# A two-layer routed network: pooling and normalising shared out anew between VectorE and ScalarE, and other group sizes in the second layer

## What was changed

VectorE now squares two blocks of each quad, ScalarE the other two. The separate pass `normalise` is gone: ScalarE's `hidden_hi` multiplies each block by the reciprocal root as it writes the hi part, and VectorE's `hidden_lo` multiplies and subtracts in one operation; both now work block by block, on 128x128. Transposes alternate between banks 4 and 3, ScalarE copies the even quads out and VectorE the odd ones, and the router's products run one quad later. ScalarE's expert weight splits 2 to 15 stand behind this stage, with the routing's exponential ahead of the eighth. In layer 1 the groups hold 13, 11 and 8 blocks for 15, 10 and 7; by the formula of `TM` that makes 20, 18 and 16 tiles for 22, 18 and 14, 54 in both.

```diff
-SIZES = ((17, 15), (15, 10, 7))
+SIZES = ((17, 15), (13, 11, 8))
@@ TensorE
-                if q >= 1:
-                    pe.wait_ge(s_hT, q)
+                if q >= 2:
+                    pe.wait_ge(s_hT[q % 2], q // 2)
...
-                        mm = pe.transpose(bank16(4)[:, (k * QB + j) * P:(k * QB + j + 1) * P],
+                        mm = pe.transpose(bank16(4 - q % 2)[:, (k * QB + j) * P:(k * QB + j + 1) * P],
...
-                if q >= 1:
-                    logits(q - 1)
+                if q >= 2:
+                    logits(q - 2)
+            logits(NQ - 2)
             logits(NQ - 1)
@@ ScalarE
-                for j in range(QB):
+                for j in range(2, QB):
                     b = QB * q + j
                     ins = nc.scalar.activation(squares_out[:, j * D:j * D + D], pooled[:, b, :], ACT.Square,
                                                accum_out=ssq[:, b:b + 1])
...
-                act.wait_ge(s_h0, q + 1)
-                nc.scalar.copy(hl[:, QB * q:QB * q + QB, 0:D], pooled[:, QB * q:QB * q + QB, :]).then_inc(s_hhi, 1)
+                act.wait_ge(s_h0, 1)
+                for b in range(QB * q, QB * q + QB):
+                    ins = nc.scalar.mul(hl[:, b, 0:D], pooled[:, b, :], rr[:, b:b + 1])
+                ins.then_inc(s_hhi, 1)
...
             for q in range(NQ):
                 hidden_hi(q)
-                split0(q + 2)
-            route_act(0, 0)
-            for i in range(NQ + 2, E0):
+                if q >= 2 and q % 2 == 0:
+                    copy_hT(q - 2)
+            copy_hT(NQ - 2)
+            for i in range(2, E0):
+                if i == 8:
+                    route_act(0, 0)
                 split0(i)
@@ VectorE
+            def squares(q):
+
+                dve.wait_ge(s_pooled, q + 1)
+                for j in range(2):
+                    b = QB * q + j
+                    ins = v.scalar_tensor_tensor(squares_out[:, j * D:j * D + D], pooled[:, b, :], 1.0, pooled[:, b, :],
+                                                 ALU.mult, ALU.mult, accum_out=ssq[:, b:b + 1])
+                link(ins)
...
-            def normalise(q):
-                bs = slice(QB * q, QB * q + QB)
-                v.tensor_tensor(pooled[:, bs, :], pooled[:, bs, :],
-                                rr[:, bs].unsqueeze(2).broadcast_to([P, QB, D]), ALU.mult).then_inc(s_h0, 1)
...
-                v.tensor_tensor(hl[:, bs, D:2 * D], pooled[:, bs, :], hl[:, bs, 0:D],
-                                ALU.subtract).then_inc(s_hlo, 1)
+                for b in range(QB * q, QB * q + QB):
+                    ins = v.scalar_tensor_tensor(hl[:, b, D:2 * D], pooled[:, b, :], rr[:, b:b + 1], hl[:, b, 0:D],
+                                                 ALU.mult, ALU.subtract)
+                ins.then_inc(s_hlo, 1)
...
-            normalise(0)
-            normalise(1)
             for q in range(NQ):
                 hidden_lo(q)
-                if q + 2 < NQ:
-                    normalise(q + 2)
-                if q >= 1:
+                if q >= 2 and q % 2 == 0:
                     copy_hT(q - 1)
             copy_hT(NQ - 1)
             route(0, 0)
```

More of the change, by code:

```diff
@@ L272, in build @@
         s_pool = sem("s_pool"); s_pooled = sem("s_pooled"); s_ssq = sem("s_ssq"); s_sqrt = sem("s_sqrt")
-        s_h0 = sem("s_h0"); s_hhi = sem("s_hhi"); s_hlo = sem("s_hlo"); s_hTp = sem("s_hTp"); s_hT = sem("s_hT")
+        s_h0 = sem("s_h0"); s_hhi = sem("s_hhi"); s_hlo = sem("s_hlo"); s_hTp = sem("s_hTp"); s_hT = [sem("s_hT_even"), sem("s_hT_odd")]
         s_lg = [sem("s_lg0"), sem("s_lg1")]; s_diff = [sem("s_diff0"), sem("s_diff1")]
@@ L557, in logits @@
             def logits(q):
-                pe.wait_ge(s_hT, q + 1)
+                pe.wait_ge(s_hT[q % 2], q // 2 + 1)
                 for j in range(QB):
@@ L824, in hidden_hi, with copy_hT @@
             def hidden_hi(q):
-                act.wait_ge(s_h0, q + 1)
-                nc.scalar.copy(hl[:, QB * q:QB * q + QB, 0:D], pooled[:, QB * q:QB * q + QB, :]).then_inc(s_hhi, 1)
+                act.wait_ge(s_h0, 1)
+                for b in range(QB * q, QB * q + QB):
+                    ins = nc.scalar.mul(hl[:, b, 0:D], pooled[:, b, :], rr[:, b:b + 1])
+                ins.then_inc(s_hhi, 1)
+            def copy_hT(q):
+                act.wait_ge(s_hTp, q + 1)
+                nc.scalar.copy(hT[:, :, q * QB * P:(q + 1) * QB * P],
+                               bank16(4 - q % 2).rearrange("p (k t) -> p k t", k=2)).then_inc(s_hT[q % 2], 1)
             def split0(i):
@@ L1139, in copy_hT @@
                 v.tensor_copy(hT[:, :, q * QB * P:(q + 1) * QB * P],
-                              bank16(4).rearrange("p (k t) -> p k t", k=2)).then_inc(s_hT, 1)
+                              bank16(4 - q % 2).rearrange("p (k t) -> p k t", k=2)).then_inc(s_hT[q % 2], 1)
             def route(l, g):
@@ L1232, in rms_scale @@
                 dve.wait_ge(s_sqrt, 1)
-                link(v.reciprocal(rr[:, :], sq[:, :]))
-            def normalise(q):
-                bs = slice(QB * q, QB * q + QB)
-                v.tensor_tensor(pooled[:, bs, :], pooled[:, bs, :],
-                                rr[:, bs].unsqueeze(2).broadcast_to([P, QB, D]), ALU.mult).then_inc(s_h0, 1)
+                v.reciprocal(rr[:, :], sq[:, :]).then_inc(s_h0, 1)
+                dve.wait_ge(s_h0, 1)
             def hidden_lo(q):
-                bs = slice(QB * q, QB * q + QB)
                 dve.wait_ge(s_hhi, q + 1)
-                v.tensor_tensor(hl[:, bs, D:2 * D], pooled[:, bs, :], hl[:, bs, 0:D],
-                                ALU.subtract).then_inc(s_hlo, 1)
+                for b in range(QB * q, QB * q + QB):
+                    ins = v.scalar_tensor_tensor(hl[:, b, D:2 * D], pooled[:, b, :], rr[:, b:b + 1], hl[:, b, 0:D],
+                                                 ALU.mult, ALU.subtract)
+                ins.then_inc(s_hlo, 1)
             masks(4)
@@ L1249, in _ @@
             pool_divide(1)
+            squares(0)
             masks(5)
             pool_divide(2)
+            squares(1)
             masks(6)
             pool_divide(3)
+            squares(2)
             masks(7)
             pool_divide(4)
+            squares(3)
             late_constants()
@@ L1258, in _ @@
                 pool_divide(q)
+                squares(q - 1)
+            squares(NQ - 1)
             split0(0)
```

## What the kernel has to compute

```python
# layer 0: attention pooling of x (32 blocks of 128 rows, 128 wide), then 14 routed and 2 shared experts
p = softmax(where(mask, tanh(x @ W1 + b1) @ v, -1e30))
pooled = einsum('bjl,bld->bjd', p, x) / cnt
ms = mean(pooled * pooled, axis=-1)
h = pooled * rsqrt(ms + eps)                      # each expert has its own weight on h
x = x + top2(silu(h @ w1[e]) @ w2[e]) + shared    # top 2 of 14 by pooled @ router_w
# layer 1: one 128x128 matrix per block, then 8 routed experts
c = einsum('bti,bio->bto', x, W[cat]) + b[cat]
x = x + top2((silu(c @ gate_w[e] + gate_b) * (c @ up_w[e] + up_b)) @ down_w[e] + down_b)
```

## The kernel as it stood

| | |
|---|---|
| time, median of 3 (lowest to highest) | 494.94 us (494.23 to 496.18) |
| profiled execution: its time, and its span | 495.85 us, 494.0 us |
| busy: PE, DVE, ACT, POOL | 358.7, 382.6, 277.4, 277.6 us |
| first routing starts (DVE, L1156) | 70.36 us |
| layer 1: first scatter, last scatter of the first group | 291.31, 329.36 us |
| layer 1: first tile's rows on TensorE | 333.15 us |
| layer 1: two later loads of rows, two tiles apart | 350.59, 355.22 us |
| layer 1: first gather of groups 0 and 1 | 396.90, 442.39 us |
| layer 1: last gather starts | 483.54 us |

### Profiler output for the unedited kernel

The page is one execution under the profiler, slowest core; times in us unless marked ns, Lnnn a source line. Parts: engine busy times, 40 slices in busy tenths (PEclk is TensorE's granted clock), DMA queues, the critical chain, the costliest instruction groups (busy, mean ns, idle before and its releaser), DMA issues.

```text
span 494.0 us, 12648 instructions
## 1 busy us (share of the span) xinstructions
PE 358.7 (73%) x4128; PEld 299.1 (61%) x4128; DVE 382.6 (77%) x988; ACT 277.4 (56%) x680; POOL 277.6 (56%) x278
## 2 busy tenths in 40 slices
PE   4965355596678999999949182709999999999300
PEld 1344342364567889988827151408999999999300
DVE  4565877898876889888977777645888888888982
ACT  2367836784666566656558171615767776776200
POOL 8000002888887740077777777777772067737772
PEclk9997557799799999999965555557999999999855
DMA  8999114444357999999631181135999889995552
GB/s 196 303 376 398 43 50 124 118 132 141 105 192 227 334 351 339 344 336 357 203 98 51 52 328 58 54 89 175 325 359 327 307 303 347 347 354 195 152 144 65
DMA packets 83412, 108.68 MB, mean 220 GB/s; under 512 B 10416, under 2 KB 62752, under 8 KB 83360
## 3 DMA queue, kind: packets, MB, share of 16 engines
q1 hardware_dynamic: 43760, 61.78, 35.8%
q10 hardware_dynamic: 31056, 29.39, 18.8%
q0 software_dynamic: 8544, 16.88, 11.7%
HBM read 35.08 MB, written 34.60 MB: 141 GB/s over the span
## 4 chain that ended last, share of the span: by engine, by line
PE 47%; DVE 24%; ACT 9%; issue 9%; POOL 6%; DMA 3%; ACTq 1%; POOLq 0%; DVEq 0%; SPq 0%
POOL records L428 6%; PE ps L653 5%; PE ps L654 5%; PE ps L655 5%; PE ps L632 3%; PE ps L669 3%; PE ps L671 3%; PE ps L670 3%; DVE hidden_hi L1334 2%; ACT hidden L907 2%; DVE hidden_lo L1339 2%; PE ps L484 2%; PE ps L727 2%; DVE y_rows L1348 2%; DMA expert_out<-y_rows 1%
## 5 line engine op out<-in xcount | busy, mean ns | idle before, releaser
L416 POOL DMA_INDIRECT rows<-rows_hl,slot_index x128 | 141.8, 1108 | 110.3 <-DVE slot_index L1192 71.6
L428 POOL DMA_INDIRECT records<-expert_out,slot_index x94 | 91.6, 974 | 57.9 <-DMA expert_out<-y_rows 29.8
L900 ACT COPY xt<-ps 128x512 f16<-128x512 f16 x112 | 65.6, 588 | 53.0 <-PE ps L632 36.0
L428 POOL DMA_INDIRECT xT<-expert_out,slot_index x32 | 32.2, 1008 | 38.7 <-DMA expert_out<-y_rows 29.3
L632 PE MATMUL ps<-ident,row_ring 128*128 128x128 f16 x448 | 43.6, 221 | 10.4 <-issue 9.7
L653 PE MATMUL ps<-xt,record_ring 128*128 128x256 f16 x172 | 48.0, 279 | 1.9 <-ACT xt L900 1.3
L654 PE MATMUL ps<-xt,record_ring 128*128 128x256 f16 x172 | 47.9, 279 | 0.0
L655 PE MATMUL ps<-xt,record_ring 128*128 128x256 f16 x172 | 47.8, 278 | 0.0
L653 PE MATMUL ps<-xt,hT 128*128 128x256 f16 x160 | 43.7, 273 | 1.3 <-issue 0.4
L669 PE MATMUL ps<-record_ring,hidden_hi 128*128 128x128 f16 x232 | 43.3, 219 | 1.1 <-DVE y_rows L1348 1.1
L654 PE MATMUL ps<-xt,hT 128*128 128x256 f16 x160 | 43.6, 273 | 0.0
(11 more groups left out here) (260 smaller groups left out, 1183.4 us busy)
## 6 DMA issues: line engine op xcount, KB each, us to landing
row_ring<-rows ACTq DMA_DIRECT2D x56, 256.0 KB, 3.9
expert_out<-y_rows ACTq DMA_DIRECT2D x56, 256.0 KB
record_ring<-records SPq DMA_DIRECT2D x28, 418.0 KB
hT<-records SPq DMA_DIRECT2D x26, 418.0 KB, 4.8
record_ring<-records SPq DMA_DIRECT2D x30, 256.0 KB, 3.9
hT<-records SPq DMA_DIRECT2D x28, 256.0 KB
rows<-cond_w SPq DMA_DIRECT2D x1, 3840.0 KB, 13.3
rows<-cond_w SPq DMA_DIRECT2D x1, 3584.0 KB, 21.3
```

Source lines behind the costliest of these rows:

```text
L416: nc.gpsimd.indirect_dma_start(rows_d[g], bass.IndirectOffsetOnAxis(ap=idx[:, l, k, b:b + 1], axis=0), hl[:, b, :], None).then_inc(s_scat[ ...
L428: nc.gpsimd.indirect_dma_start(gathered(l, b)[:, k, :], None, y_d[g], bass.IndirectOffsetOnAxis(ap=idx[:, l, k, b:b + 1], axis=0)).then_in ...
L900: nc.scalar.copy(xt[:, b, :, :].rearrange("p k s -> p (k s)"), bank16(b)[:, 0:2 * SLOTS]).then_inc(s["xt"], 1)
```

## On the chip

The kernel now needs 1.2% less time.

The changed kernel takes 489.64 us (median of 4 runs, 488.92 to 489.79) where the kernel before takes 495.15 us beside it (494.23 to 496.18): 0.9882 of its time, 95% interval 0.9852 to 0.9913, or 5.5 us. Forecast were 486.0 us, with a range of 482.5 to 490.0.

The account below looks back on a forecast made before the run. VectorE, then ScalarE, was taken to bound layer 0's normalising stage, and GpSimd's scatters to hold back layer 1's tiles. 494.9 - 5.0 (layer 0) - 4.5 (layer 1) = 485.4, taken as 486.0 us for contention; range 482.5 to 490.0.

Parts of the forecast that it names:

- The pace of the normalising stage: Layer 0: VectorE's 1.89 us a quad gives way to ScalarE's 1.67 us by estimate; 3.5 us saved.
- the 0.6 us of the first quad: Layer 0's normalising stage: the first quad was to come 0.6 us earlier, counted within the 3.5 us saved.
- Half the squares to VectorE: Layer 0: ScalarE loses 0.58 us a quad; pooling waits for it only in last quads and before the root: 1.5 us.
- I expect the whole 5 us to pass on.: Layer 0: weight splits moved behind the stage delay nothing, shared experts start behind both, so all 5 us saved pass on.
- Two blocks fewer in layer 1's first group: Layer 1: four fewer GpSimd scatters of 1.27 us before the tiles, which start 5 us earlier.
- The end: Layer 1: group 1's first gather 9.6 us earlier, 38 gathers for 34 behind it cost 5.1 us; net 4.5 us.
- The condition that those stores are in when GpSimd comes to them: Layer 1's end: the net 4.5 us needs the last group's stores, two tiles longer but shifted 5 us, in on time.
- The fear that earlier tiles would wait for the second group's scatters: Layer 1, adverse case: this wait eats the rest while costlier block-wise operations leave the first stage no gain: 495 us.

## Afterwards

### Why the prediction was right in direction and 3.6 us too low

The main cause of the measured gain: VectorE and ScalarE reach the first routing of layer 0 4.15 us earlier, and in layer 1 the expert stage starts 5.07 us earlier relative to the first scatter, because its first group needs four transfers of GpSimd fewer. The main cause of the shortfall: TensorE's clock, in the profiled execution at its lower level of 1.2 GHz for some 10 us instead of 7 around the second routing and for some 3 us once more in the shared experts' last products. Of the lead 2.24 us were left at layer 0's first tile and 1.37 us at its first gather, where 5.0 were forecast. With TensorE kept busy there in both kernels by 47 products that nobody reads, the lead at that gather is 3.73 us. A smaller part is the normalising stage, which saved 1.2 us less than forecast; and 0.87 us of the lead went between the first tile and the first gather, at a granted clock of 1.00 in both kernels, which stays open.

1. **The pace of the normalising stage** was forecast to pass from VectorE, 1.89 us a quad, to ScalarE at 1.67 us. Right: 1.63 us, with ScalarE idle between its operations only once, 0.23 us ahead of its last copy, and VectorE waiting for it up to 0.51 us after the first quad. The saving of the stage was mis-sized, 3.5 us forecast and 2.3 us measured (4.15 less the 1.83 won ahead of the root). The term that did not come is the 0.6 us of the first quad: its low part starts 1.78 us after the root's reciprocal where it started 1.77 us after it before, and block by block it takes 1.14 us where one operation took 0.69. From the first quad's low part to the last one's it is 11.04 us instead of 12.46, 1.4 us saved, and from there to the routing 2.87 instead of 3.78, 0.9 us saved with the last copy outside the loop.

2. **Half the squares to VectorE** was put at 1.5 us, for ScalarE's shorter work in the last quads and ahead of the root. Measured: the root is ready 1.83 us earlier, and only 0.71 us of it is that VectorE's mean of the squares starts earlier (50.05 for 50.76 us). The other 1.1 us, which the forecast did not name, come from ScalarE's loading of a function table for the root. It stands behind the last squares; before, VectorE waited for it, and now it is over before the mean starts. ScalarE before, then after:

```profile
50.71 1.28 ACT L839 ACT_TABLE_LOAD   x1
```

```profile
48.33 1.28 ACT L848 ACT_TABLE_LOAD   x1
```

VectorE's wait ahead of the reciprocal fell from 1.43 to 0.29 us. On VectorE two blocks cost about 0.5 us a quad, in time that it had.

3. **"I expect the whole 5 us to pass on."** This is the step that failed, and it held for the order of the work only. The second routing's slots were even 5.06 us earlier, but some 1.2 us of that is not the order of the work, as the same instructions, in a kernel with the change to layer 0 alone and layer 1's groups as before, led by 3.88 us there. Behind it the lead shrank to 3.86 us while the clock was low and to 2.24 us at the first tile, after the second fall. The loss belongs to the execution and not to the change's code alone: the kernel with the change to layer 0 alone, the same up to layer 0's first gather but for the length of an early fill, reached it at 205.50 us where the full change did at 207.75, with 7 us of low clock and without a second fall. The kernel before with the new group sizes alone, its layer 0 as before, had 10 us of low clock, and reached the gather 1.04 us later than the kernel before. The 47 products brought the full change to 486.65 us and 203.42. The kernel before gains from them as well, 494.14 us at 0.9964 (0.9937 to 0.9990), so the clock's price was already in it and the changed kernel's profiled execution paid more of it. The Trainium skill, TensorE: Matmul & The Clock Gate, Part 1, says that the observation by which the clock is set runs freely, without regard to when a kernel starts, and that cold stretches therefore vary from run to run. The traces agree: low stretches of 7 and of 10 us were seen with either form of layer 0. In a second series of the changed kernel one execution took 489.54 us and three 487.09 to 487.78.

4. **Two blocks fewer in layer 1's first group** start the tiles 5 us earlier: right, 6.65 less 1.58 is 5.07 us, and 4.86 us with the group sizes as the only change, which alone took 492.98 us (0.9921, 3.9 us).

5. **The end** was summed as 9.6 us for the second group's gathers, less 5.1 us for four more gathers behind them. The total is near, the path is not. The second group's gathers came 14.6 us earlier, 13.1 us if counted from the first scatter, which led by 1.58; the expert stage itself gave 1.2 us of the difference to 9.6, as its last product led by 7.84 us where its first tile led by 6.65, and where the other 2.3 us come from is open. GpSimd then stood 3.18 us until the last group's stores had landed, and from there 16 gathers ran, where before 34 ran in one stretch from the second group's first on. The condition that those stores are in when GpSimd comes to them did not hold. From layer 0's first gather to the last one the kernel needs 270.6 us instead of 275.7: 5.0 us, against 4.5 forecast. That the total came out near is luck: the second group's gathers were earlier than forecast by 3.5 us, and the wait of 3.18 us took most of it back.

6. **The fear that earlier tiles would wait for the second group's scatters** did not come true: with the new groups the last product of the expert stage was 7.84 us earlier than before, more than the 6.65 us by which the stage began.

The measured 489.64 us lies inside the range by 0.4 us only. The second series of the same kernel, 487.60 us and 8.2 us less than the kernel before beside it, lies nearer to the forecast of 8.9 us less; the gain differs by 2.7 us between the two series, and the shortfall explained here is 3.6.

### What to carry to other kernels

A lead won ahead of a stretch in which TensorE idles and then has to hurry is not safe: read the granted clock on both sides of the idle time, and price what a longer low stretch would cost. Filler products in the idle time before products that others wait for can pay: here 47 of them made the kernel before 1.8 us faster. They need not: 11 of them ahead of the last product alone kept the clock up there and gained nothing in the median, 488.42 us against 487.60. When groups share one queue of transfers, a smaller first group starts the next stage earlier by its transfers, and the last group then decides the end by its stores plus its own gathers. Compare profiles of several executions before a loss of 1 to 2 us is laid to the code.

### What was not expected of the hardware

TensorE's clock fell to 0.50 at 142.1 us, when it had just stood idle for 2.49 us and had gone back to work at 141.71; in the kernel before, with the new group sizes alone and in layer 0's part alone the clock stayed at 1.00 at the same place after the same gap of 2.49 us. Executions of the changed kernel differ by up to 2.4 us in the same series, 487.09 to 489.54 us, and those of the kernel before by 6.8 us, 493.95 to 500.77. The row shows the gap, in the changed kernel:

```profile
141.71 0.23 PE L610 MATMUL ps<-records,y_rows 128*128 128x128 f16 x1 [2.49 <-DVE y_rows L1300]
```
